# Audio tower on one core: feed-forward norm, row copies, row places and weighted additions spread over more rounds

## The chip, the core and the metric

The kernel is one program on one core of a Trainium2 chip. The metric is device time in microseconds (us): the median of three runs before the change, and one profiled execution beside them. Five engines work at once, each in its own order: PE (TensorE), DVE (VectorE), ACT (ScalarE), POOL (GpSimd) and SP, which here only issues transfers. They meet at semaphores: an instruction waits until a counter has reached a value, and everything behind it on the same engine waits too.

## What is computed

Sixteen audio clips (`B` = 16) become 750 frames (`NF`) of 192 features each (`E`). Then one attention layer and one feed-forward layer with a routed mixture of experts are added on, each behind a layer norm. Cut to what matters:

```python
h = tok(x)                                  # frames, power spectrum, mel, log, DCT, projection: (16, 750, 192)
h = h + attn(layernorm(h))                  # 12 heads of 16, low-rank q, k, v, softmax over 750 keys
h = h + ffn(layernorm(h))

def ffn(x):                                 # xt: (tokens, 192)
    scores = softmax(xt @ gate_w.T)         # 8 experts in 4 groups
    keep the 2 best groups of scores + gate_b, then the 2 best experts idx
    w = scores[idx]
    g_e = swiglu((xt @ W1[e] + B1[e]) * (xt @ W3[e] + B3[e]))
    out = sum over the 2 experts of w * (g_e @ W2[e] + B2[e]) + shared_ffn(xt)
```

## The kernel before, in words

A clip's 750 rows lie on 125 partitions (`TP`), six to a partition (`J`). After a setup that makes the embeddings of all clips, the clips run through a software pipeline. One **body** `b` (0 to 15) holds the feed-forward products of clip `b - 2` and then three **sections**, one for each group of four heads of clip `b`'s attention. A section has 24 **rounds** `k` (`TILES`). Each round has an A tile (scores for the row maximum, for a later round: two matmuls on PE, then one `tensor_reduce` on DVE, line 1107) and a B tile (scores again, less the maximum: two matmuls on PE, then one exponential on ACT, line 899), and on PE one part of the product of the probabilities with V. The tiles go through three PSUM slots in turn, so the B tile of round k cannot begin before DVE has read the A tile of round k - 1, and the A tile of round k not before ACT has done the B tile of round k - 2. Nothing else lets the engines drift apart: PE can run about a round and a half ahead of DVE or ACT.

Other stages of neighbouring clips are put between the rounds by hand. `schedule` lists a section's tiles for PE, with extra F tiles (gate and transposes of the clip before, section 0), R (row counts of the experts, section 1, after round 20) and P tiles (norm, transposes and projections of clip `b + 2`, section 2, the first after round 2). The `att` function of each engine walks this list and calls the small pieces of work ("hooks") at fixed rounds.

The stages that the change touches, for clip m = `b - 1` unless said otherwise:

- **Norm.** DVE makes the statistics in rounds 5 to 8 of section 0 (`ffn_norm`, line 1142). POOL turns them into a scale and an offset `nmr` and signals `rstd2_ready` (line 600). ACT's `ffn_apply` (line 849) writes the normed rows `hn2` in rounds 11 and 12, six instructions of line 857, then fills the repeated columns (line 861, `ln2_ready`). PE's F tiles after round 14 transpose `hn2`. Both `hn2` and `xrow` are parts of the tile `hx`.
- **Row copies.** Behind that, in the same call, ACT writes the high halves of the rows that go to the experts, `xrow` (lines 862 and 864, `rows_hi`). POOL's `low_rows` (lines 681 and 682) waits for `rows_hi` and writes the low halves.
- **POOL's order.** In `body` of the POOL block: `add_attention` of the clip before, `ffn_norm`, `low_rows`, then `gather_rows(b - 2)` (12 indirect loads of expert outputs into `yg`, line 700), `route(b - 1)` (the ranking of the experts, up to `mask_ready`), `add_attention(b, 0)`, `pre_norm(b + 2)`, `scatter_rows(b - 1)` (12 indirect stores of `xrow`, line 692), `add_attention(b, 1)`, `third_parts(b + 2)`.
- **Weighted additions.** DVE's `add_rows(b - 2, step)` (line 1266) waits in step 0 until all 12 loads have landed (`yt_gathered`), and adds the gathered rows times their shares to the result, 12 instructions of line 1274, three in each of rounds 10 to 13 of section 1. The rounds 6 to 9 hold the statistics of `pre_norm(b + 2)`.
- **Row places.** When PE's R tile is there, DVE's `places` (line 1176) works out the places of the rows in 13 small instructions and signals `table_ready` and, at the end, `dest_ready`, for which `scatter_rows` waits.

The last clips have no later sections to lie in: behind body 15 the norm, gate, route and scatter of clip 15 run in a row, written out at the end of each engine's block (the tail).

Of the kernel before, what the change touches and what calls it, by code (L numbers as in the profile page):

```python
# [109 lines left out]
def build(nc, x, melT, dct, w_proj, b_proj, vqT, uqh, vkT, uk, vvT, uv, bqh, bk, bv, muT, mv, gwT, gb,  # L110
# [4 lines left out]
    with ctx:  # L115
# [654 lines left out]
        def _(act):  # L770
# [77 lines left out]
            def ffn_apply(m, step):  # L848

                if step == 0:  # L850
                    act.wait_ge(rstd2_ready, m + 1)
                    wait(act, rows_turned, (U - SH) * m)
                    wait(act, rows_scattered, 192 * m)
                    if m == 0:
                        act.wait_ge(rows_zeroed, 16 * 8)
                for j in range(3 * step, 3 * step + 3):
                    ins = nc.scalar.activation(hn2[:, j, 0:E], hA[:, j, :], ACT.Identity, bias=nmr[:, j:j + 1], scale=rstd[:, 1, j:j + 1])  # L857
                if step == 1:
                    ins.then_inc(ch_dup, 1)
                    act.wait_ge(ch_dup, m + 1)  # L860
                    nc.scalar.activation(hn2[:, :, E:256], hn2[:, :, 128:E], ACT.Copy).then_inc(ln2_ready, 1)
                    nc.scalar.activation(xrow[:, :, 0:128], hn2[:, :, 0:128], ACT.Copy)
                    act.wait_ge(ln2_ready, m + 1)
                    nc.scalar.activation(xrow[:, :, 256:512].rearrange("p j (t c) -> p j t c", t=2)[:, :, :, 0:64],
                                         hn2[:, :, 128:256].rearrange("p j (t c) -> p j t c", t=2), ACT.Copy).then_inc(rows_hi, 1)
# [11 lines left out]
            def att(b, g, tiles, before=None, hold=False):  # L877

                for tile, s in in_slot(tiles):
                    k = tile[1]  # L880
                    if ("F", 0) in tiles and tile[0] == "B":
                        if k in (11, 12):
                            ffn_apply(b - 1, k - 11)
# [77 lines left out]
            for step in range(2):  # L961
                ffn_apply(B - 1, step)
# [3 lines left out]
            gate_exp(B - 1)  # L966
            ffn(B - 1)
# [5 lines left out]
        def _(dve):  # L973
# [202 lines left out]
            def places(m, s):  # L1176

                o = ps[0:TP, 2 * s, 0:(J + 1) * NX].rearrange("p (j e) -> p j e", j=J + 1)
                i = m % 2
# [12 lines left out]
                chq.link(V_.tensor_tensor(picked, onehot[:], place[:, None, :, :].broadcast_to([TP, 2, J, NX]), op=MUL))  # L1192
                chq.link(V_.tensor_reduce(destf[:], picked, axis=AX.X, op=ADD))
                V_.tensor_copy(dest[:, i, :], destf[:].rearrange("p k j -> p (k j)"))
                chq.link(V_.tensor_tensor(picked, onehot[:], sc[:, None, :, :].broadcast_to([TP, 2, J, NX]), op=MUL))
                V_.tensor_reduce(share[:, i, :, :], picked, axis=AX.X, op=ADD).then_inc(dest_ready, 1)  # L1196
                chq.end()

            def att(b, g, tiles, pre=False):

                before = None if (isinstance(b, int) and b == 0 and g == 0) else (b, g - 1) if g > 0 else (b - 1, 2)
                for tile, s in in_slot(tiles):
# [10 lines left out]
                    if kind == "R":  # L1213
                        places(b - 1, s)
                    if kind == "B":
# [3 lines left out]
                        if ("F", 0) in tiles:  # L1219
                            if 5 <= k < 9:  # L1220
                                ffn_norm(b - 1, k - 5)
                            if k in (15, 16):
                                ffn_low(b - 1, k - 15)
                        if pre and 6 <= k < 10:
                            pre_norm(b + 2, k - 6)
                        if ("R", 0) in tiles and b >= 2 and 10 <= k < 14:
                            add_rows(b - 2, k - 10)
# [39 lines left out]
            def add_rows(m, step):  # L1267
# [4 lines left out]
                k, y = step // 2, hBs[m % 2]  # L1272
                for j in range(3 * (step % 2), 3 * (step % 2) + 3):
                    ins = V_.scalar_tensor_tensor(y[:, j, :], yg[:, k, j, :], share[:, m % 2, k, j:j + 1], y[:, j, :], op0=MUL, op1=ADD)  # L1274
                if step == 1:
                    chs.link(ins)
                    chs.end()
                if step == 3:
                    ins.then_inc(y_added, 1)

            def ffn(m):
                chg.begin(m)
                dve.wait_ge(proj_done, 7 * min(m + 4, B))
                for u in range(U):
                    if m == B - 1 and u == 2:
                        places(m, 2)
# [43 lines left out]
            for step in range(4):  # L1330
                add_rows(B - 2, step)
            ffn(B - 1)
            for step in range(4):
# [457 lines left out]
```

## Time and profile before

| what | value |
|---|---|
| runs | 3228.77, 3237.31, 3254.28 us (median 3237.31) |
| profiled execution | 3231.93 us, its span 3230.2 us |
| PE busy | 2781.1 us (86%) |
| DVE busy | 1935.4 us (60%) |
| ACT busy | 1691.2 us (52%) |
| POOL busy | 1177.2 us (36%) |
| granted PE clock, mean of the span | 0.887 of full |
| chain that ended last, by engine | PE 54%; DVE 19%; ACT 9%; issue 7%; DMA 4%; POOL 4% |

The span runs from the first to the last instruction of the profiled execution. Busy PE includes time at half clock, so 86% is not 86% of what PE could do. A timeline row gives the start in us from the start of the span, the busy time, the engine, the line, what is written from what, the shape, and in brackets the idle time before it with what ended it. A row can hold several instructions of one kind (xN).

### The profile page before, as it was taken

How to read it: one execution, taken by the hardware profiler on the slowest of the kernel's cores; microseconds unless marked ns; L12 is line 12 of the kernel's file. 1: busy time of each engine (PE TensorE's matmuls, PEld its weight loads, DVE VectorE, ACT ScalarE, POOL GpSimd, SP SyncE). 2: the span in 40 equal slices, each digit the busy share in tenths (PEclk: the TensorE clock that was granted, in tenths of full speed). 3: DMA queues.
4: the chain of work that ended last, by engine and by line, in shares of the span. 5: the costliest groups of instructions: out<-in, count | busy, mean ns of one | idle time of the engine just before them, and what ended most of it. 6: DMA issues, size and time to landing. Idle time of an engine off the chain costs nothing.

```text
span 3230.2 us, 56875 instructions
## 1 busy us (share of the span) xinstructions
PE 2781.1 (86%) x20625; PEld 1583.1 (49%) x20625; DVE 1935.4 (60%) x3916; ACT 1691.2 (52%) x2547; POOL 1177.2 (36%) x1528
## 2 busy tenths in 40 slices
PE   4867989898998989898998989899998989898924
PEld 2534445545454544545464554545454554545513
DVE  3324766666667575666667565666657575676433
ACT  1113665656565565656465564656565564656612
POOL 2162124351606253250705244160615244243362
PEclk8676999989898998989798898999799998999967
DMA  6325233333342523333342432343342432342212
GB/s 173 116 74 127 56 82 102 86 84 97 80 118 44 140 63 102 85 91 92 78 119 49 125 79 74 104 100 91 73 121 53 133 71 77 95 104 65 67 44 89
DMA packets 271500, 292.62 MB, mean 91 GB/s; under 512 B 67712, under 2 KB 251376, under 8 KB 269232
## 3 DMA queue, kind: packets, MB, share of 16 engines
q1 hardware_dynamic: 223934, 232.98, 27.0%
q0 software_dynamic: 46400, 55.54, 6.9%
q8 instruction: 174, 2.85, 0.4%
q10 hardware_dynamic: 898, 0.47, 0.1%
q14 instruction: 94, 0.77, 0.1%
HBM read 163.64 MB, written 123.95 MB: 89 GB/s over the span
## 4 chain that ended last, share of the span: by engine, by line
PE 54%; DVE 19%; ACT 9%; issue 7%; DMA 4%; POOL 4%; SPq 2%; POOLq 0%; ACTq 0%; DVEq 0%
PE ps L1342 48%; DVE negm L1107 8%; ACT big L899 3%; DMA hx<-xs_scratch 2%; DVE st L1053 2%; PE ps L1429 2%; ACT hx L857 1%; PE ps L1604 1%; ACT rest L810 1%; PE ps L1524 1%; DVE hB L1274 1%; DVE h0t L1274 1%; ACT parts L829 1%; DVE xA L1237 1%; PE ps L1635 1%
## 5 line engine op out<-in xcount | busy, mean ns | idle before, releaser
L1107 DVE TENSOR_REDUCE negm<-ps 125x1 f32<-125x750 f32 x1152 | 1064.4, 934 | 656.2 <-PE ps L1342 645.8
L899 ACT ACTIVATE big<-ps 125x750 f32<-125x750 f32 x1152 | 904.7, 793 | 788.8 <-PE ps L1342 783.7
L1342 PE MATMUL ps<-qs,ks 99*125 99x375 bf16 x2304 | 664.3, 373 | 102.1 <-DVE negm L1107 94.1
L1342 PE MATMUL ps<-ks,qs 96*125 96x375 bf16 x2304 | 638.2, 362 | 94.6 <-ACT big L899 61.5
L1342 PE MATMUL ps<-big,V 125*32 125x188 f32 (+1 forms) x9216 | 636.9, 359 | 2.7
L1342 PEld LDWEIGHTS ps<-qs,ks 99*125 99x125 bf16 x2304 | 245.1, 145 | 471.9 <-DVE negm L1107 230.7
L1342 PEld LDWEIGHTS ps<-ks,qs 96*125 96x125 bf16 x2304 | 312.1, 150 | 262.9 <-ACT big L899 99.5
L593 POOL TENSOR_TENSOR h0t<-h0t,onrm 125x384 f32<-125x384 f32 x48 | 49.6, 1032 | 1023.7 <-DVE onrm L1138 1023.5
L1342 PEld LDWEIGHTS ps<-big,V 125*32 125x32 f32 x9216 | 203.0, 113 | 338.9 <-issue 330.5
L692 POOL DMA_INDIRECT xs_scratch<-hx,dest x192 | 230.7, 1202 | 214.9 <-DVE share L1196 161.2
L700 POOL DMA_INDIRECT parts<-ys_scratch,dest x192 | 243.1, 1266 | 103.0 <-issue 56.7
L1237 DVE TENSOR_TENSOR xA<-ps,h1s 128x384 f32<-128x384 f32 (+2 forms) x208 | 112.8, 542 | 231.8 <-ACT h1s L917 210.3
L619 POOL TENSOR_TENSOR parts<-rest,parts 128x750 bf16<-128x750 f32 x64 | 98.1, 1534 | 315.6 <-ACT parts L829 315.6
L911 ACT ACTIVATE xTs<-ps 128x1024 f16<-128x1024 f16 (+1 forms) x160 | 154.6, 966 | 44.7 <-PE ps L1604 44.4
L1342 PE MATMUL ps<-w2e,ggT 97*128 (+1 forms) x800 | 164.2, 329 | 0.0
L917 ACT ACTIVATE h1s<-ps,wsc 128x384 f32<-128x384 f32 (+2 forms) x208 | 117.6, 566 | 75.5 <-PE ps L1342 75.4
L1342 PE MATMUL ps<-wAh,xTs 128*128 x608 | 148.7, 326 | 0.0
L939 ACT ACTIVATE xA<-xA 128x192 f32<-128x192 f32 (+2 forms) x208 | 74.0, 356 | 140.8 <-DVE xA L1239 140.4
L1342 PEld LDWEIGHTS ps<-w2e,ggT 97*128 97x128 f32 (+1 forms) x800 | 124.9, 189 | 2.9
L1604 PE MATMUL ps<-idh,hx 128*128 128x128 f16 x1216 | 95.0, 220 | 32.9 <-DMA hx<-xs_scratch 30.1
L810 ACT ACTIVATE rest<-ps 128x750 f32<-128x750 f32 x64 | 50.7, 792 | 131.6 <-PE ps L1342 120.8
L612 POOL TENSOR_SCALAR hn<-hn,mvr,rstd 125x192 f32<-125x192 f32 x96 | 104.0, 1090 | 0.1
(225 smaller groups left out, 3716.4 us busy)
## 6 DMA issues: line engine op xcount, KB each, us to landing
hx<-xs_scratch SPq DMA_DIRECT2D x48, 768.0 KB, 10.3
ys_scratch<-parts SPq DMA_DIRECT2D x144, 192.0 KB, 1.9
qs<-qk_scratch SPq DMA_DIRECT2D x288, 93.8 KB, 4.2
ks<-qk_scratch SPq DMA_DIRECT2D x288, 93.8 KB, 5.0
qk_scratch<-parts SPq DMA_DIRECT2D x32, 562.5 KB, 4.8
v_scratch<-vtmp SPq DMA_DIRECT2D x16, 1125.0 KB
V<-v_scratch SPq DMA_DIRECT2D x48, 375.0 KB
h_scratch<-h0t SPq DMA_DIRECT2D x16, 562.5 KB
```

Source lines behind the costliest of these rows:

```text
L612: ins = P_.tensor_scalar(hP[:, j, :], hP[:, j, :], mvr[:, j, 0:1], rstd[:, 0, j:j + 1], SUB, MUL)
L619: P_.tensor_tensor(parts[0:rows, t, 2, :], rest[0:rows, t % 2, :], parts[0:rows, t, 1, :], op=SUB).then_inc(parts_ready, 1)
L692: P_.indirect_dma_start(out=xs_dram[m % 2], out_offset=bass.IndirectOffsetOnAxis(ap=dest[:, m % 2, J * k + j:J * k + j + 1], axis=0), in_= ...
L700: P_.indirect_dma_start(out=yg[:, k, j, :], out_offset=None, in_=ys_dram[m % 2], in_offset=bass.IndirectOffsetOnAxis(ap=dest[:, m % 2, J * ...
L810: nc.scalar.activation(halves(rest[0:rows, t % 2, :]), slot(s, rows), ACT.Copy).then_inc(raw_ready, 1)
L899: nc.scalar.activation(halves(probs[:, i % 2, h, :]), slot(s, TP), ACT.Exp).then_inc(exp_done, 1)
L911: nc.scalar.activation(xTs[:, u % 2, 0:w], ps[:, 4, :].bitcast(fp16)[:, 0:w], ACT.Copy).then_inc(rowsT_ready, 1)
L917: nc.scalar.activation(h1s[0:r, u % 2, 0:w, :], ps[0:r, 2 * (u % 2):2 * (u % 2) + w, 0:2 * I], ACT.Identity, scale=wsc[0:r, 8:9]).then_inc ...
L1107: V_.tensor_reduce(negm[:, n:n + 1], slot(s, TP), axis=AX.XY, op=MAX, negate=True).then_inc(max_done, 1)
L1237: V_.tensor_tensor(hh[0:r, 0:w, :], ps[0:r, f:f + w, 2 * I:4 * I], h1s[0:r, u % 2, 0:w, :], op=MUL).then_inc(hh_ready, 1)
L1342: return nc.tensor.matmul(o, l, r, start=start, stop=stop)
L1604: ins = nc.tensor.transpose(o[:, c0:c0 + 128], hx[:, (n + i) % RING, 128 * k:128 * k + 128], idh[:])
```

## The change

The same instructions run on the same data, at other rounds, and no wait is taken out:

- `ffn_apply` runs in rounds 10, 11 and 12 of section 0, two rows each, instead of three rows each in 11 and 12.
- The two `xrow` copies leave `ffn_apply`. As `high_rows` they run in rounds 19 and 21 of section 0; in the tail they stand behind `gate_exp`.
- `add_rows` has 12 steps of one instruction, in rounds 8 to 19 of section 1, instead of four steps of three in rounds 10 to 13.
- `places` has three parts: up to the table at the R tile, and the rest in rounds 21 and 22.

```diff
 # ACT
-                for j in range(3 * step, 3 * step + 3):
+                for j in range(2 * step, 2 * step + 2):
                     ins = nc.scalar.activation(hn2[:, j, 0:E], hA[:, j, :], ACT.Identity, bias=nmr[:, j:j + 1], scale=rstd[:, 1, j:j + 1])
-                if step == 1:
+                if step == 2:
                     ins.then_inc(ch_dup, 1)
                     act.wait_ge(ch_dup, m + 1)
                     nc.scalar.activation(hn2[:, :, E:256], hn2[:, :, 128:E], ACT.Copy).then_inc(ln2_ready, 1)
+
+            def high_rows(m, step):
+
+                if step == 0:
+                    act.wait_ge(ln2_ready, m + 1)
                     nc.scalar.activation(xrow[:, :, 0:128], hn2[:, :, 0:128], ACT.Copy)
-                    act.wait_ge(ln2_ready, m + 1)
+                else:
                     nc.scalar.activation(xrow[:, :, 256:512].rearrange("p j (t c) -> p j t c", t=2)[:, :, :, 0:64],
                                          hn2[:, :, 128:256].rearrange("p j (t c) -> p j t c", t=2), ACT.Copy).then_inc(rows_hi, 1)
...
-                        if k in (11, 12):
-                            ffn_apply(b - 1, k - 11)
+                        if 10 <= k < 13:
+                            ffn_apply(b - 1, k - 10)
+                        if k in (19, 21):
+                            high_rows(b - 1, (k - 19) // 2)
                         if k == 22:
                             gate_exp(b - 1)
...
             copy_logits(B - 1, 2)
             gate_exp(B - 1)
+            for step in range(2):
+                high_rows(B - 1, step)
             ffn(B - 1)
...
 # DVE
-                        places(b - 1, s)
+                        places(b - 1, s, 0)
...
+                        if ("R", 0) in tiles and PLACE_AFTER < k <= PLACE_AFTER + 2:
+                            places(b - 1, None, k - PLACE_AFTER)
                         if pre and 6 <= k < 10:
                             pre_norm(b + 2, k - 6)
-                        if ("R", 0) in tiles and b >= 2 and 10 <= k < 14:
-                            add_rows(b - 2, k - 10)
+                        if ("R", 0) in tiles and b >= 2 and 8 <= k < 8 + 2 * J:
+                            add_rows(b - 2, k - 8)
...
-                k, y = step // 2, hBs[m % 2]
-                for j in range(3 * (step % 2), 3 * (step % 2) + 3):
-                    ins = V_.scalar_tensor_tensor(y[:, j, :], yg[:, k, j, :], share[:, m % 2, k, j:j + 1], y[:, j, :], op0=MUL, op1=ADD)
+                k, j, y = step // J, step % J, hBs[m % 2]
+                ins = V_.scalar_tensor_tensor(y[:, j, :], yg[:, k, j, :], share[:, m % 2, k, j:j + 1], y[:, j, :], op0=MUL, op1=ADD)
```

On ACT, in section 0 of a body, the rows before the change, from the eleven exponentials of rounds 0 to 10 to the three of rounds 12 to 14:

```order
L899 ACTIVATE big<-ps 125x750 [waits pv_done,b_done] x11
L857 ACTIVATE hx<-h0t,nmr,rstd 125x192 [waits rows_scattered,rows_turned,rstd2_ready]
L857 ACTIVATE hx<-h0t,nmr,rstd 125x192 x2
L899 ACTIVATE big<-ps 125x750 [waits pv_done,b_done]
L857 ACTIVATE hx<-h0t,nmr,rstd 125x192 x3
L861 ACTIVATE hx<-hx 125x6x64 [waits ch_dup]
L862 ACTIVATE hx<-hx 125x6x128
L864 ACTIVATE hx<-hx 125x6x2x64 [waits ln2_ready]
L899 ACTIVATE big<-ps 125x750 [waits pv_done,b_done] x3
```

The same stretch of ACT in the change, from the ten exponentials of rounds 0 to 9 up to the exponential of the gate (the exponentials of the rounds are now line 906, the two copies lines 867 and 869):

```order
L906 ACTIVATE big<-ps 125x750 [waits pv_done,b_done] x10
L857 ACTIVATE hx<-h0t,nmr,rstd 125x192 [waits rows_scattered,rows_turned,rstd2_ready]
...
L861 ACTIVATE hx<-hx 125x6x64 [waits ch_dup]
L906 ACTIVATE big<-ps 125x750 [waits pv_done,b_done] x3
...
L846 ACTIVATE xTs<-ps 8x750 [waits gate_turned,gate_done]
L867 ACTIVATE hx<-hx 125x6x128 [waits ln2_ready]
L906 ACTIVATE big<-ps 125x750 [waits pv_done,b_done] x2
L869 ACTIVATE hx<-hx 125x6x2x64
L906 ACTIVATE big<-ps 125x750 [waits pv_done,b_done]
L875 ACTIVATE sc<-lg 125x48 [waits dest_ready,logits_ready]
```

The copy that signals `rows_hi` moved from ahead of round 12's exponential to ahead of round 21's.

On POOL nothing moves. These are its rows around the wait for `rows_hi`, alike in both kernels:

```order
L603 COPY h0t<-h0t 125x1152
L681 TENSOR_TENSOR hx<-hx 125x6x128 [waits rows_hi]
L682 TENSOR_TENSOR hx<-hx 125x6x64
L700 DMA parts<-ys_scratch,dest 125x192 [waits yt_stored]
L700 DMA parts<-ys_scratch,dest 125x192 x11
L583 TENSOR_TENSOR idle<-idle 1x1 [waits gexp_ready]
```

The 12 loads (line 700, into `yg`, a part of the tile `parts`) stand behind the wait for `rows_hi` before and after.

On DVE, in section 1, the rows of rounds 8 to 12 before the change:

```order
L1053 BN_STATS st<-hn 125x6 x2
L1107 TENSOR_REDUCE negm<-ps 125x1 [waits a_done,ch_pre]
L1057 MEMSET ve 125x6
...
L1107 TENSOR_REDUCE negm<-ps 125x1 [waits a_done]
L1274 SCALAR_TENSOR_TENSOR hB<-parts,share,hB 125x192 [waits yt_gathered]
L1274 SCALAR_TENSOR_TENSOR hB<-parts,share,hB 125x192 x2
L1107 TENSOR_REDUCE negm<-ps 125x1 [waits a_done]
L1274 SCALAR_TENSOR_TENSOR hB<-parts,share,hB 125x192 x3
```

The same place of DVE in the change (the reduce is now line 1116, the addition line 1288):

```order
L1062 BN_STATS st<-hn 125x6 x2
L1288 SCALAR_TENSOR_TENSOR hB<-parts,share,hB 125x192 [waits yt_gathered,ch_pre]
L1116 TENSOR_REDUCE negm<-ps 125x1 [waits a_done]
L1066 MEMSET ve 125x6
...
L1288 SCALAR_TENSOR_TENSOR hB<-parts,share,hB 125x192
L1116 TENSOR_REDUCE negm<-ps 125x1 [waits a_done]
L1288 SCALAR_TENSOR_TENSOR hB<-parts,share,hB 125x192
```

The wait for `yt_gathered` moved from round 10 to round 8, ahead of the reduce of round 9's A tile, and each later round carries one addition.

## Rows read from the trace of the kernel before

**Rows 1.** PE timeline, body 7, section 1: B tiles 10, 13, 23; P transposes.

```profile
1569.91 0.54 PE L1342 MATMUL ps<-qs,ks 99*125 99x375 bf16 x2
...
1576.03 0.54 PE L1342 MATMUL ps<-qs,ks 99*125 99x375 bf16 x2 [1.39 <-DVE negm L1107]
...
1598.48 0.89 PE L1342 MATMUL ps<-qs,ks 99*125 99x375 bf16 x2
...
1607.97 2.71 PE L1429 MATMUL ps<-idf,hn 125*128 125x125 f32 x12
```

**Rows 2.** Windows of body 7: busy us by engine (instructions), PE clock, DMA, GB/s.

```profile
1533.20:1541.20 8.00, 7.36 (x47) 4.65 (x48) 2.52 (x6) 5.59 (x8) 6.88 (x6) 0.62 0.28 94
...
1565.20:1573.20 8.00, 7.30 (x72) 3.42 (x69) 7.93 (x25) 4.78 (x6) 6.90 (x17) 1.00 0.10 29
...
1581.20:1589.20 8.00, 8.00 (x48) 3.22 (x47) 3.93 (x7) 3.00 (x4) 2.27 (x3) 0.50 0.01 2
```

**Rows 3.** POOL timeline: first row of low_rows in bodies 1, 2, 8 and 14.

```profile
452.12 1.64 POOL L681 TENSOR_TENSOR hx<-hx 125x768 f16<-125x768 f32 x1 [4.72 <-ACT hx L864]
...
619.86 1.64 POOL L681 TENSOR_TENSOR hx<-hx 125x768 f16<-125x768 f32 x1 [4.70 <-ACT hx L864]
...
1717.82 1.64 POOL L681 TENSOR_TENSOR hx<-hx 125x768 f16<-125x768 f32 x1 [4.70 <-ACT hx L864]
...
2810.77 1.64 POOL L681 TENSOR_TENSOR hx<-hx 125x768 f16<-125x768 f32 x1 [4.70 <-ACT hx L864]
```

**Rows 4.** PE timeline, section 0 of body 7: A tile of round 14.

```profile
1533.84 0.89 PE L1342 MATMUL ps<-ks,qs 96*125 96x375 bf16 x2 [2.56 <-ACT big L899]
```

**Rows 5.** ACT timeline, section 0 of body 7: second row copy; exponential of round 20.

```profile
1532.28 0.83 ACT L864 ACTIVATE hx<-hx 125x768 f16<-125x768 f32 x1
...
1549.86 0.80 ACT L899 ACTIVATE big<-ps 125x750 f32<-125x750 f32 x1 [0.45 <-PE ps L1342]
```

**Rows 6.** POOL timeline of body 7: low_rows, twelfth load, last of route.

```profile
1533.18 1.64 POOL L681 TENSOR_TENSOR hx<-hx 125x768 f16<-125x768 f32 x1 [4.70 <-ACT hx L864]
...
1552.91 1.21 POOL L700 DMA_INDIRECT parts<-ys_scratch,dest  x1 [0.30 <-issue]
...
1571.95 1.70 POOL L673 TENSOR_TENSOR earlier<-earlier,mask 125x8 bf16<-125x8 bf16 x6
```

**Rows 7.** Timeline of the tail: first and last load (POOL), gate exponential (ACT), additions (DVE).

```profile
3092.54 1.76 POOL L700 DMA_INDIRECT parts<-ys_scratch,dest  x1 [0.20 <-issue]
...
3101.39 0.24 ACT L870 ACTIVATE sc<-lg 125x48 f32<-125x48 f32 x1 [2.30 <-DVE lg L1173]
...
3109.88 1.21 POOL L700 DMA_INDIRECT parts<-ys_scratch,dest  x1 [0.30 <-issue]
...
3113.56 4.80 DVE L1274 SCALAR_TENSOR_TENSOR h0t<-parts,share,h0t 125x192 f32<-125x192 f32 x12 [12.20 <-DMA parts<-ys_scratch,dest]
```

**Rows 8.** DVE timeline, section 1 of body 7: statistics of round 8, additions of round 10.

```profile
1568.27 0.61 DVE L1053 BATCH_NORM_STATS2 st<-hn 125x6 f32<-125x192 f32 x2
...
1571.32 1.09 DVE L1274 SCALAR_TENSOR_TENSOR hB<-parts,share,hB 125x192 f32<-125x192 f32 x3
```

**Rows 9.** The page, costliest groups: the reduce of the A tiles (busy, mean ns, idle before).

```profile
L1107 DVE TENSOR_REDUCE negm<-ps 125x1 f32<-125x750 f32 x1152 | 1064.4, 934 | 656.2 <-PE ps L1342 645.8
```

**Rows 10.** PE timeline, start of body 0: B tiles, rounds without a product with V.

```profile
316.93 0.86 PE L1342 MATMUL ps<-qs,ks 99*125 99x375 bf16 x2 [5.32 <-DMA qs<-mTs]
...
320.76 0.50 PE L1342 MATMUL ps<-qs,ks 99*125 99x375 bf16 x2
```

**Rows 11.** Timeline of body 7 and the next: rows loaded (SP's queue), first transpose (PE).

```profile
1621.58 2.21 SPq L455 DMA_DIRECT2D hx<-xs_scratch  x2
...
1660.04 0.61 PE L1604 MATMUL ps<-idh,hx 128*128 128x128 f16 x8
```

**Rows 12.** PE timeline, section 1 of body 14: B tiles of rounds 10 and 23.

```profile
2846.56 0.54 PE L1342 MATMUL ps<-qs,ks 99*125 99x375 bf16 x2
...
2867.21 0.54 PE L1342 MATMUL ps<-qs,ks 99*125 99x375 bf16 x2
```

## What is predicted

> **What bounds the kernel now.** I read the page first: no engine is full, so the stages have to be looked at one by one. Three views do that: the windows (busy time by stretch), the timelines of PE, DVE, ACT and POOL for one body, and the list of the 16 places where POOL begins `low_rows`, which gives each body's length. I take body 7 as the pattern. In the attention sections PE sets the pace while its clock is full: a tile of two matmuls takes 0.54 us [rows 1]. In rounds 10 to 13 of section 1 DVE is full (7.93 of 8 us [rows 2]) because three additions are put on every reduce. PE then waits, 1.39 us at the worst [rows 1], and from there its granted clock stands at 0.50 of full, which is 1.2 of 2.4 GHz [rows 2], with PE busy all the time. The same tile now takes 0.89 us, and ten rounds take 1598.48 - 1576.03 = 22.45 us, 2.245 us each [rows 1]. The clock comes back only where the P transposes stand in section 2 [rows 1]. That fall is in all twelve bodies 2 to 13; in ten of them it comes within rounds 11 to 16 of section 1, in bodies 10 and 12 near its end. What it costs is seen in the lengths [rows 3]: body 1, which has no additions, lasts 619.86 - 452.12 = 167.74 us, bodies 2 to 13 last (2810.77 - 619.86) / 12 = 182.58 us on the mean, body 7 1717.82 - 1533.18 = 184.64 us [rows 3, 6].
>
> A smaller burst stands in section 0: ACT writes normed rows and copies between two exponentials, PE stands for 2.56 us [rows 4], and the clock falls there too, to a mean of 0.62 over 8 us [rows 2].
>
> **The change part by part.** All instructions stay; only their places change, so I follow what each is waited for by.
>
> *Row copies, and the loads behind them.* Now `rows_hi` is given at 1532.28 + 0.83 = 1533.11 [rows 5], and POOL, which waits for it, ends its twelfth load at 1552.91 + 1.21 = 1554.12 [rows 6]: 21.01 us later, for `low_rows` and twelve loads. From the end of the last load to the landing the tail shows 3113.56 - (3109.88 + 1.21) = 2.47 us, because DVE waits there for nothing else [rows 7]. So the loads are there at 1556.59, and DVE asks for them at 1571.32 [rows 8]: 14.73 us to spare. In the change the second copy runs behind the exponential of round 20, which ends at 1549.86 + 0.80 = 1550.66 [rows 5]; `rows_hi` comes at 1551.49, 18.38 us later. POOL's order is the old one, so the loads wait with it and land at 1551.49 + 21.01 + 2.47 = 1574.97.
>
> *Weighted additions.* The first addition now stands behind the statistics of round 8, at 1568.27 + 0.61 = 1568.88 [rows 8], 2.44 us earlier than before. 14.73 - 18.38 - 2.44 = -6.09: **DVE stands for 6.1 us in every body that has additions.** Both ends of this gap lie in the same stretch of rounds, so a faster section 0 shifts them together. Behind the waiting instruction stands the reduce of round 9's A tile, and for that waits PE's B tile of round 10. It begins at 1574.97 + 0.36 (a third of 1.09 [rows 8]) + 0.93 [rows 9] = 1576.26 instead of 1569.91 [rows 1]. PE has then been idle for some 6 us; 2.56 us [rows 4] and 1.39 us [rows 1] were followed by the half clock, so this will be too. Before, it was the tile of round 13 that began at 1576.03. So the fall comes three rounds early: round 23 begins at 1576.26 + 13 x 2.245 = 1605.45 instead of 1598.48, **+6.97 us**. At half clock DVE has room for its single additions (0.36 + 0.93 of 2.245 us), so that the spreading itself brings nothing here.
>
> What ends the half clock decides this term. In body 7 PE was busy without a gap (8.00 of 8 us) at 0.50 [rows 2], and it took the transposes to end it [rows 1]; at the start of body 0, with no products with V between, it ended 3.9 us after the tiles began [rows 10]. The Trainium skill (TensorE: Matmul & The Clock Gate, Part 1, What's actually happening) says it otherwise: "the default state is throttled, and activity releases the throttle", so steady work after the stall would bring the clock back. By that rule section 1 ends about where it does now, by the rows 6.97 us later; the trace of body 7 doesn't bear the rule out for this mixture of tiles.
>
> *Norm.* The two copies (0.83 us each) leave the burst, and the exponential of round 10 (0.80 us) moves behind the wait for `nmr` [rows 5]: ACT is through 0.86 us earlier. If PE's shorter gaps keep the clock up, more is won: 0.62 over 8 us is 6.1 us at half clock, worth at most 6.1 x (1 - 0.54 / 0.89) = 2.4 us [rows 1, 2]. The ends are 0, since a gap of 1.39 us was enough for the fall in section 1 [rows 1], and 3.3; between them I take **-2.0 us**. The copies in rounds 19 and 21 lie in ACT's idle time (0.45 us before round 20 alone [rows 5]).
>
> *Row places.* The same instructions; `dest_ready` comes two rounds later, some 4.5 us. POOL is late anyway: `route` ended at 1571.95 + 1.70 = 1573.65 [rows 6] and now ends about 18.4 us later, at 1592. PE's R tile, behind round 20, is then at about 1576.26 + 10 x 2.245 = 1598.7, so it doesn't wait. What waits is the scatter and with it SP's loading of rows, some 9 us later than 1621.58, against a first use at 1660.04 [rows 11]; even 10 us of flight leave room. I cost this at nothing; if that cover were gone, the price would be a few us a body.
>
> *Tail.* Here nothing hides the move. The copies now follow the gate's exponential: 3101.39 + 0.24 + 2 x 0.83 = 3103.29, and 21.01 us later the loads of the clip before are issued, at 3124.30 instead of 3111.09 [rows 7]. `route` of the last clip, the scatter and all expert products stand behind them: **+13.2 us.**
>
> **The sum.** A body of the changed kernel lasts 184.64 + 6.97 - 2.0 = 189.6 us, 7.0 over the mean of 182.58, since those that lose the clock later now lose it as early as all: 12 x 7.03 = +84.4. Body 14 keeps its clock now (0.54 us tiles to round 23 [rows 12]). It will get the stall (B tile of round 10 6.35 us late), 13 rounds of 2.245 instead of 20.65 us in all [rows 12], and a section 2 that begins at half clock, (1607.97 - 1598.48) x (1 - 0.54 / 0.89) = 3.7 [rows 1]: 6.35 + 29.19 - 20.65 + 3.7 - 2.0 = +16.6. Body 15 the same, and its section 2 has no transposes between the rounds: between 0 and 24 x 2 x (0.89 - 0.54) = 16.8 more [rows 1], I take half, +25.0. Body 1 gains 2.0. Together 84.4 + 16.6 + 25.0 + 13.2 - 2.0 = +137 us. The profiled execution took 3231.9 us, 5 us under the median and within the runs: **3369 us.**
>
> **Rivals.** *The clock returns within section 1.* The trace of body 0 speaks for it [rows 10], the ten long falls against it. Two rounds at half, eleven at body 14's mean of 20.65 / 13 = 1.59 us: round 23 begins at 1598.2, section 2 at full clock (-3.7), norm -2.0: 178.7 us a body, 12 x -3.9 = -47; bodies 14 and 15 +5.7 each, tail +13, body 1 -2: 3207 us. The Trainium skill's rule above would have it so.
>
> *The additions don't wait, and the spreading does what the change says* (faster). This needs the loads 6.1 us sooner at round 8, for instance loads that don't stand behind `low_rows`; from that point the clock would hold as in body 1. A body is then 167.74 + 12 x 0.36 - 2.0 = 170.1 us: 12 x -12.5 = -150, bodies 1, 14 and 15 -6, tail +13: 3089 us. Against it stands POOL's order, which the change leaves alone.
>
> *The half clock outlasts the P transposes*, say by ten rounds: 10 x (2.245 - 1.59) x 12 = +79, 3448 us. Every fall in a section 1 ends at transposes now, so little speaks for it.
>
> **How the numbers follow.** Forecast 0.76, return of the clock 0.11, no wait 0.07, longer fall 0.06. The forecast's own range: norm 0 to 3.3 over 15 bodies (+30, -20), 0.5 us on the landing over 14 bodies (7), body 15 (8): 3334 to 3414. To hold 8 in 10 I go down to bodies that sometimes get the clock back and a little up: 3295 to 3415. A measurement tells about 1% from no change (32 us). Slower than that 0.83 (the forecast, the longer fall, a little of the return), within 0.09 (most of the return), faster 0.08 (no wait and a little of the return).
>
> **What would show it.** Right: DVE idle for about 6 us before the first addition (now line 1288), released by the loads' DMA, in bodies 2 to 15; PE idle as long, the clock at 0.50 from round 10 on to the P transposes; bodies of 189 to 190 us; the first of the twelve tail loads 13 us later. Wrong: additions that begin without a wait, a clock of 1.00 through rounds 12 to 20, or bodies under 182 us.

## The result, and the profile after

Four runs of the changed kernel took 3331.34 to 3343.84 us, median 3335.81, beside 3239.23 us for the kernel before on the same chip: a ratio of 1.0297, 95% interval 1.0251 to 1.0344. The change makes the kernel 3% slower. The profiled execution took 3333.51 us with a span of 3331.7 us, 101.5 us more than the span before; the forecast was +137.

The page of the changed kernel: PE's busy line, the granted clock in 40 slices, the chain, and two groups (busy, mean ns | idle before, releaser):

```profile
PE 2842.3 (85%) x20625; PEld 1584.8 (48%) x20625; DVE 1942.2 (58%) x3916; ACT 1688.0 (51%) x2547; POOL 1159.7 (35%) x1528
...
PEclk8676999979897979989797989979797989979857
...
PE 53%; POOL 12%; DVE 10%; ACT 9%; issue 8%; DMA 6%; SPq 2%; POOLq 0%; DVEq 0%; ACTq 0%
...
L1116 DVE TENSOR_REDUCE negm<-ps 125x1 f32<-125x750 f32 x1152 | 1066.7, 934 | 648.3 <-PE ps L1357 637.3
...
L681 POOL TENSOR_TENSOR hx<-hx 125x768 f16<-125x768 f32 x16 | 26.3, 1643 | 322.0 <-ACT hx L869 322.0
```

The reduces take as long as before [rows 9]. POOL's share of the chain went from 4% to 12%, and `low_rows` now stands 322 us for ACT's second copy. DVE's list of waits (us in total, times, longest) shows what that delays:

```profile
DVE h0t L1288 <- DMA parts<-ys_scratch,dest: 67.9, 8, 24.9
DVE hB L1288 <- DMA parts<-ys_scratch,dest: 64.5, 8, 22.7
```

The two longest are the tail's. The other 14 are bodies 2 to 15: (67.9 - 24.9 + 64.5 - 22.7) / 14 = 6.06 us each. Body 7 on POOL, then DVE, then PE, then two windows, in section 0 and behind the wait (stretch, length, busy time of PE, PEld, DVE, ACT and POOL, granted clock, DMA share, GB/s):

```profile
1548.99 1.36 POOL L598 TENSOR_TENSOR rstd<-ve,neghalf 125x6 f32<-125x6 f32 x1 [5.15 <-DVE ve L1071]
1571.60 1.65 POOL L681 TENSOR_TENSOR hx<-hx 125x768 f16<-125x768 f32 x1 [19.73 <-ACT hx L869]
1574.33 1.29 POOL L700 DMA_INDIRECT parts<-ys_scratch,dest  x1 [0.21 <-issue]
...
1591.08 1.21 POOL L700 DMA_INDIRECT parts<-ys_scratch,dest  x1 [0.30 <-issue]
```

```profile
1588.41 0.60 DVE L1062 BATCH_NORM_STATS2 st<-hn 125x6 f32<-125x192 f32 x2
1594.59 0.42 DVE L1288 SCALAR_TENSOR_TENSOR hB<-parts,share,hB 125x192 f32<-125x192 f32 x1 [5.57 <-DMA parts<-ys_scratch,dest]
1594.92 0.93 DVE L1116 TENSOR_REDUCE negm<-ps 125x1 f32<-125x750 f32 x1
```

```profile
1588.70 0.54 PE L1357 MATMUL ps<-qs,ks 99*125 99x375 bf16 x2
1595.91 0.89 PE L1357 MATMUL ps<-qs,ks 99*125 99x375 bf16 x2 [5.90 <-DVE negm L1116]
...
1633.38 0.89 PE L1357 MATMUL ps<-ks,qs 96*125 96x375 bf16 x2
...
1634.69 2.49 PE L1444 MATMUL ps<-idf,hn 125*128 125x125 f32 x12
1637.01 0.49 PE L1357 MATMUL ps<-ks,qs 96*125 96x375 bf16 x2
```

```profile
1552.00:1560.00 8.00, 6.85 (x60) 3.52 (x60) 3.66 (x4) 7.08 (x13) 0.00 (x0) 1.00 0.15 51
1600.00:1608.00 8.00, 8.00 (x47) 3.59 (x40) 5.14 (x9) 2.41 (x4) 7.21 (x13) 0.50 0.01 2
```

The loads are issued behind the copy, DVE stands 5.57 us for them, PE 5.90 us, and the tile goes from 0.54 to 0.89 us until the P transposes: the granted clock is 0.50 (1.2 of 2.4 GHz) with PE busy without a gap. Section 0 of body 7 has the full clock now (before 0.62 [rows 2]).

Bodies are compared from one start of line 598 (the norm on POOL, which the change doesn't move) to the next. First rows of the kernel before (bodies 2, 7, 14, 15, tail), then of the changed one (bodies 2, 14, 15, tail):

```profile
612.27 1.36 POOL L598 TENSOR_TENSOR rstd<-ve,neghalf 125x6 f32<-125x6 f32 x1 [5.14 <-DVE ve L1062]
1525.60 1.37 POOL L598 TENSOR_TENSOR rstd<-ve,neghalf 125x6 f32<-125x6 f32 x1 [5.15 <-DVE ve L1062]
2803.19 1.36 POOL L598 TENSOR_TENSOR rstd<-ve,neghalf 125x6 f32<-125x6 f32 x1 [5.15 <-DVE ve L1062]
2953.17 1.36 POOL L598 TENSOR_TENSOR rstd<-ve,neghalf 125x6 f32<-125x6 f32 x1 [5.14 <-DVE ve L1062]
3083.31 1.36 POOL L598 TENSOR_TENSOR rstd<-ve,neghalf 125x6 f32<-125x6 f32 x1 [2.60 <-DVE ve L1062]
```

```profile
612.70 1.36 POOL L598 TENSOR_TENSOR rstd<-ve,neghalf 125x6 f32<-125x6 f32 x1 [5.14 <-DVE ve L1071]
2863.30 1.37 POOL L598 TENSOR_TENSOR rstd<-ve,neghalf 125x6 f32<-125x6 f32 x1 [5.15 <-DVE ve L1071]
3029.77 1.36 POOL L598 TENSOR_TENSOR rstd<-ve,neghalf 125x6 f32<-125x6 f32 x1 [5.14 <-DVE ve L1071]
3172.27 1.36 POOL L598 TENSOR_TENSOR rstd<-ve,neghalf 125x6 f32<-125x6 f32 x1 [2.60 <-DVE ve L1071]
```

| stretch | before, us | after, us | difference | forecast |
|---|---|---|---|---|
| start and body 1 | 612.27 | 612.70 | +0.4 | -2.0 |
| bodies 2 to 13 | 2190.92 | 2250.60 | +59.7 | +84.4 |
| body 14 | 149.98 | 166.47 | +16.5 | +16.6 |
| body 15 | 130.14 | 142.50 | +12.4 | +25.0 |
| tail, to the end of the span | 146.89 | 159.43 | +12.5 | +13.2 |

### The profile page after: what moved, and what is told of

Same layout as the page of the kernel before. It is cut to its first block, busy times and chain, and to the rows that moved or that the text cites. A ratio compares the mean times of both kernels' runs of the same rounds, so it can differ in the third digit from the quotient of the medians.

```text
span 3331.7 us, 56903 instructions
## 1 busy us (share of the span) xinstructions
PE 2842.3 (85%) x20625; PEld 1584.8 (48%) x20625; DVE 1942.2 (58%) x3916; ACT 1688.0 (51%) x2547; POOL 1159.7 (35%) x1528
## 4 chain that ended last, share of the span: by engine, by line
PE 53%; POOL 12%; DVE 10%; ACT 9%; issue 8%; DMA 6%; SPq 2%; POOLq 0%; DVEq 0%; ACTq 0%
PE ps L1357 49%; POOL parts L700 6%; DVE negm L1116 4%; ACT big L906 3%; DMA hx<-xs_scratch 2%; DMA parts<-ys_scratch,dest 2%; PE ps L1619 1%; DMA h_scratch<-h0t 1%; ACT hx L857 1%; ACT rest L810 1%; DVE st L1062 1%; ACT parts L829 1%; PE ps L1650 1%; DVE xA L1252 1%; PE ps L1444 1%
## 5 line engine op out<-in xcount | busy, mean ns | idle before, releaser
L1357 PE MATMUL ps<-qs,ks 99*125 99x375 bf16 x2304 | 696.8, 389 | 138.0 <-DVE negm L1116 128.5
L1357 PE MATMUL ps<-ks,qs 96*125 96x375 bf16 x2304 | 664.0, 375 | 84.3 <-ACT big L906 41.3
L1357 PE MATMUL ps<-big,V 125*32 125x188 f32 (+1 forms) x9216 | 665.6, 373 | 2.7
L1357 PEld LDWEIGHTS ps<-qs,ks 99*125 99x125 bf16 x2304 | 254.1, 150 | 525.6 <-issue 284.2
L1357 PEld LDWEIGHTS ps<-ks,qs 96*125 96x125 bf16 x2304 | 321.7, 155 | 270.9 <-ACT big L906 85.6
L700 POOL DMA_INDIRECT parts<-ys_scratch,dest x192 | 233.9, 1218 | 102.7 <-issue 56.7
L681 POOL TENSOR_TENSOR hx<-hx 125x768 f16<-125x768 f32 x16 | 26.3, 1643 | 322.0 <-ACT hx L869 322.0
```

Source lines behind the costliest of these rows:

```text
L700: P_.indirect_dma_start(out=yg[:, k, j, :], out_offset=None, in_=ys_dram[m % 2], in_offset=bass.IndirectOffsetOnAxis(ap=dest[:, m % 2, J * ...
L1357: return nc.tensor.matmul(o, l, r, start=start, stop=stop)
```

## The experiments

Theory: the loads stand behind `rows_hi`, DVE waits for them, and the gap costs the clock. Rivals: the wait is a mere delay; the loss lies in the additions, the norm or the places. Ratios are to the kernel before on the same chip, with 95% intervals. "Bodies" is the mean of bodies 2 to 13 in the profiled execution (before 182.58, after 187.55).

### Undoing the wait

**Loads first.** On POOL `gather_rows` goes ahead of `low_rows`, in the bodies and in the tail:

```diff
-                    low_rows(b - 1)
                 if b >= 2:
                     gather_rows(b - 2)
                 if do_ffn:
+                    low_rows(b - 1)
                     route(b - 1)
```

> The changed kernel, but POOL issues the twelve loads ahead of low_rows, in every body and in the tail. My theory (the loads stand behind rows_hi, DVE waits 5.6 us for them at round 8, and that gap costs the clock): the loads no longer wait for rows_hi, the first addition doesn't wait, and section 1 keeps the full clock. A body then lasts body 1's 167.4 + 12 x 0.36 for the additions = 171.7 us instead of 187.55 on the mean: 12 x -15.9 = -190; body 14 -20, body 15 -16, tail -16.5 (the loads no longer stand between rows_hi and route): 3333.5 - 242 = about 3092 us. Rival 1 (the wait is only a delay, the single additions at full clock cost it anyway at round 8): 14 bodies x -5.6 and the tail -16.5: about 3239 us. Rival 2 (the clock falls later, as in the kernel before): bodies of 182.6 - 3.3 = 179.3 us, about 3183 us. Rival 3 (loads aren't what sets the body): 3317 to 3333 us.

3055.08 us, 0.9459 (0.9382 to 0.9537); bodies 168.10; the tail 3037.8 - 2894.51 = 143.3 us. POOL in body 7 of this kernel:

```profile
1443.95 1.29 POOL L700 DMA_INDIRECT parts<-ys_scratch,dest  x1 [0.22 <-issue]
...
1461.62 1.21 POOL L700 DMA_INDIRECT parts<-ys_scratch,dest  x1 [0.30 <-issue]
1463.46 1.64 POOL L681 TENSOR_TENSOR hx<-hx 125x768 f16<-125x768 f32 x1 [0.63 <-ACT hx L869]
```

The first addition on DVE, and a window of section 1 behind it:

```profile
1480.91 0.66 DVE L1288 SCALAR_TENSOR_TENSOR hB<-parts,share,hB 125x192 f32<-125x192 f32 x1
```

```profile
1490.80:1500.80 10.00, 8.11 (x76) 3.86 (x75) 9.69 (x25) 4.78 (x6) 3.61 (x4) 1.00 0.01 2
```

All loads fit into time in which POOL stood for the copy, and `low_rows` still has to wait 0.63 us for it. No body waits for loads, and the clock is 1.00 through sections 0 and 1 in eleven of bodies 2 to 13. A body is 19.45 us shorter than in the changed kernel, over three times the 6.06 us of the wait: the rest is the clock. All three rivals fall. My 3092 us were 37 too high, as they charged a body 4.3 us for the additions: it lasts 168.10 us, hardly more than body 1 of the changed kernel without additions (167.40).

**Copies early.** POOL's order and the tail stay as in the change.

```diff
-                        if k in (19, 21):
-                            high_rows(b - 1, (k - 19) // 2)
+                        if k in (13, 14):
+                            high_rows(b - 1, k - 13)
```

> The changed kernel with its two row copies in rounds 13 and 14 of section 0 instead of 19 and 21; POOL's order and the tail as in the change. My theory: rows_hi comes about 9 us sooner, more than the 5.6 us that DVE waits, so the first addition doesn't wait and the clock holds: bodies of about 171.7 us, body 14 -20, body 15 -16, tail unchanged: about 3108 us. If the two copies there make ACT so late that PE stands in section 0 and its clock falls, up to 2.4 us a body comes back: 3145 us. Rival 1 (the wait is only a delay): 14 x -5.6: 3255 us. Rival 2 (clock falls later, as before the change): 3199 us. Rival 3 (the place of the copies doesn't matter): 3333 us.

3074.33 us, 0.9496 (0.9413 to 0.9579); bodies 169.58; DVE waits for loads only in the tail, which lasts 159.1 us as in the change. Bodies 5 and 9 still lose the clock, behind a gap of 1.36 us. The other end of the same chain gives the same result in the bodies, so it is the chain and not POOL's order by itself.

**Copies in between.**

```diff
-                        if k in (19, 21):
-                            high_rows(b - 1, (k - 19) // 2)
+                        if k in (17, 19):
+                            high_rows(b - 1, (k - 17) // 2)
```

> The changed kernel with the row copies in rounds 17 and 19 instead of 19 and 21: rows_hi about 4.2 us sooner, so DVE still waits, but 1.4 us instead of 5.6 us. It tells the wait apart from the clock. Theory A (what PE's gap costs is mainly the clock, and a small gap is followed by the half clock as the 1.39 us were in the kernel before): bodies 4.2 us shorter, 183.4 us, 3333.5 - 14 x 4.2 = about 3275 us. Theory B (a gap that small keeps the clock): bodies of about 170 us, 3333.5 - 12 x 17.5 - 35 = about 3090 us. In between if it falls in some bodies only.

3315.28 us, 1.0185 (1.0122 to 1.0247); bodies 186.50. The expected wait missed; ACT, then DVE in body 7 of this kernel:

```profile
1571.62 0.83 ACT L867 ACTIVATE hx<-hx 125x768 f16<-125x768 f32 x1
...
1576.26 0.82 ACT L869 ACTIVATE hx<-hx 125x768 f16<-125x768 f32 x1
```

```profile
1601.33 0.43 DVE L1288 SCALAR_TENSOR_TENSOR hB<-parts,share,hB 125x192 f32<-125x192 f32 x1 [4.11 <-DMA parts<-ys_scratch,dest]
```

The second copy comes behind the gate copy of line 846 and starts 19.06 us after the norm on POOL (1557.20), against 1570.69 - 1548.99 = 21.70 in the changed kernel: 2.6 us sooner, not 4.2, and the wait is 4.11 us. So this run says nothing of a small gap. The mean wait of the 14 bodies is (56.9 - 24.7 + 51.4 - 22.9) / 14 = 4.34 us by DVE's list of waits, 1.72 less than in the change, and a body is 1.05 us shorter: with the clock still lost, less wait gives no more than itself.

**Tail back.** In ACT's tail:

```diff
+            for step in range(2):
+                high_rows(B - 1, step)
             for i in range(2):
                 prep_tile(B - 1, i, i)
             copy_logits(B - 1, 2)
             gate_exp(B - 1)
-            for step in range(2):
-                high_rows(B - 1, step)
```

> The changed kernel with the tail's two row copies back directly behind the norm, ahead of the transposes and the gate's exponential; everything else as in the change. My theory: the tail's loads start 13.35 us sooner, and nothing hides it: 3333.5 - 13.3 = about 3320 us, with the tail from ffn_norm to the end at 146 instead of 159.4 us. Rival (the tail is set by something else, as the gate's exponential through route): no change, 3333 us.

3315.42 us, 1.0263 (1.0180 to 1.0346). The interval overlaps the change's, so the whole time alone can't show it; the tail does: 3298.9 - 3151.15 = 147.75 instead of 159.43 us, 11.7 of the 13.3 us expected.

### One part alone, on the kernel before

**Copies late alone.** Only the two copies leave `ffn_apply`, as `high_rows`; norm, additions, places and tail as before.

```diff
+                        if k in (19, 21):
+                            high_rows(b - 1, (k - 19) // 2)
```

> The kernel before with one edit: the two row copies go to rounds 19 and 21 of section 0 (norm in two steps, places and additions as before, tail as before). My theory: the loads land about 18.4 us later against 14.7 us to spare at the additions of round 10, so DVE waits about 3.7 us there, the clock falls at round 11 or 12 instead of 13 and the bodies are 1 to 3 us longer; body 14 loses the clock too (+14), body 15 about +10; the burst in section 0 without the copies gives back up to 1.7 us a body: 3237 + 24 + 24 - 12 = about 3270 us (3245 to 3295). Rival (copies late cost nothing, the loss of the change is in its other parts): 3237 - 15 x 1.7 = about 3212 us, and no wait of DVE for the loads.

3277.1 us, 1.0125 (1.0040 to 1.0210); bodies 185.06, bodies 14 and 15 13.2 and 11.1 us longer. DVE's waits:

```profile
DVE hB L1283 <- DMA parts<-ys_scratch,dest: 47.7, 8, 22.7
DVE h0t L1283 <- DMA parts<-ys_scratch,dest: 37.3, 8, 12.2
```

Less the tail's two: (47.7 - 22.7 + 37.3 - 12.2) / 14 = 3.58 us each, where 3.65 was worked out from the rows of before (18.38 - 14.73). Moving two copies of 0.83 us is enough to make the kernel slower, by 1.3%.

**Additions alone.** With the change's `add_rows`, and nothing else of it:

```diff
-                        if ("R", 0) in tiles and b >= 2 and 10 <= k < 14:
-                            add_rows(b - 2, k - 10)
+                        if ("R", 0) in tiles and b >= 2 and 8 <= k < 8 + 2 * J:
+                            add_rows(b - 2, k - 8)
```

> The kernel before with one edit: the weighted additions one to a round in rounds 8 to 19, not three to a round in rounds 10 to 13. Norm, row copies and places as before. My theory: rows_hi comes early as before, so the loads land about 12 us ahead of round 8 and nothing waits; without the burst DVE never falls behind and section 1 keeps the full clock. A body is then that of the run with the loads first (168.1 us) plus the 3.3 us that the old norm costs in section 0: 171.4 instead of 182.58; 12 x -11.2 = -134, bodies 14 and 15 about as before: 3237 - 134 = about 3103 us. Rival (with the old norm's half clock in section 0, or with DVE's added work in rounds 8 to 19, the clock falls in section 1 anyway): 3210 to 3240 us.

3179.81 us, 0.9787 (0.9736 to 0.9839); bodies 176.88. Neither theory nor rival: no body waits for loads, but ten of bodies 2 to 13 lose the clock in section 1. Five (2, 4, 5, 6 and 8) lose it behind a gap of 1.60 to 1.66 us, four later (3, 10, 12 and 13), behind the row places, body 11 earlier. PE in body 8 of this kernel, where it falls:

```profile
1739.18 0.54 PE L1341 MATMUL ps<-qs,ks 99*125 99x375 bf16 x2 [1.66 <-DVE negm L1107]
...
1740.48 0.60 PE L1341 MATMUL ps<-qs,ks 99*125 99x375 bf16 x2
...
1742.42 0.89 PE L1341 MATMUL ps<-qs,ks 99*125 99x375 bf16 x2
```

Ahead of that gap DVE splits the maxima of the scores (four small instructions, 1.7 us busy), and the addition of that round stands on top. Bodies 10 and 13 pass a gap of 1.66 us there with the clock up and lose it at the row places, which are still in one burst here (see places in one burst again).

**Norm alone.** Additions, places and the tail's order as before.

```diff
-                        if k in (11, 12):
-                            ffn_apply(b - 1, k - 11)
+                        if 10 <= k < 13:
+                            ffn_apply(b - 1, k - 10)
+                        if k in (13, 14):
+                            high_rows(b - 1, k - 13)
```

> The kernel before with one edit: the norm in three steps in rounds 10 to 12 of section 0, and its two row copies behind them in rounds 13 and 14 (early enough for the loads); additions three to a round as before. My theory: section 0 keeps the full clock, 3.3 us shorter in 15 bodies, and section 1 loses the clock in its burst as before: 3237 - 49 = about 3188 us, bodies 2 to 13 at 179.3 us. If the copies in rounds 13 and 14 hold ACT up so that the clock falls, 3237 - 15 x 0.9 = 3224 us. Rival (what section 0 gains is given back at the burst in section 1): 3237 us.

3245.32 us, 1.0018 (0.9989 to 1.0047); bodies 180.60. My number was wrong and the rival right in the sum: bodies 2 to 13 are 2.0 us shorter, but the burst of additions still costs the clock, now in bodies 14 and 15 too (162.02 us instead of 149.98, 137.45 instead of 130.14).

**Places alone.** With the change's `places`, and nothing else of it:

```diff
-                        places(b - 1, s)
+                        places(b - 1, s, 0)
...
+                        if ("R", 0) in tiles and PLACE_AFTER < k <= PLACE_AFTER + 2:
+                            places(b - 1, None, k - PLACE_AFTER)
```

> The kernel before with one edit: the row places in three parts, the second and third one and two rounds behind the R tile. dest_ready comes some 4.5 us later; the scatter and SP's row loads have more room than that. My theory: no change, 3237 us within 10 us, PE's wait for the loaded rows (62.9 us in all before) unchanged. Rival (the scatter is late for PE's products, or places alone change DVE's load enough to keep the clock): a difference of over 1%, up to 5 us a body, 3160 or 3310 us.

3207.36 us, 0.9942 (0.9894 to 0.9990): a small gain, between my "no change" and the rival's 1%; bodies 180.51. PE's wait for the loaded rows is 62.3 us, as expected. Bodies 7 and 8 (173.13 and 171.17 us) have the clock back up, or never lost it, when the places come, and keep it; in the kernel before bodies 10 and 12 came there with the clock up and lost it. How much of the gain is the places' and how much the chance of the earlier falls stays open.

### One part undone, on the version with the loads first

**Additions in bursts again**, with the `add_rows` of before:

```diff
-                        if ("R", 0) in tiles and b >= 2 and 8 <= k < 8 + 2 * J:
-                            add_rows(b - 2, k - 8)
+                        if ("R", 0) in tiles and b >= 2 and 10 <= k < 14:
+                            add_rows(b - 2, k - 10)
```

> The version with the loads first, with the weighted additions back in bursts of three in rounds 10 to 13. Norm and row places stay spread, copies in rounds 19 and 21, nothing waits for the loads. Theory: the burst alone costs section 1 its clock, as it did in the run with the norm alone (bodies 2 to 13 at 180.6 us): 3055 + 12 x 12.5 + some 20 for bodies 14 and 15 = about 3225 us. Rival (any one burst is forgiven while the rest is spread): about 3060 us.

3189.65 us, 0.9862 (0.9812 to 0.9912); bodies 180.02, bodies 14 and 15 unharmed (146.29 and 127.46 us), which the expected 20 us were for. The burst alone costs the clock (in bodies 6 and 8 for a few rounds only), and 11.9 us a body.

**Norm in two steps again**, three rows each; the copies stay in rounds 19 and 21.

```diff
-                        if 10 <= k < 13:
-                            ffn_apply(b - 1, k - 10)
+                        if k in (11, 12):
+                            ffn_apply(b - 1, k - 11)
```

> The version with the loads first, with the norm back in two steps of three rows in rounds 11 and 12 of section 0; the two copies stay in rounds 19 and 21. Theory A (the parts are independent: section 1 keeps the clock, the norm costs 1.5 to 3.3 us in section 0): 3055 + 15 x 2.4 = about 3090 us. Theory B (the falls in section 1 of the run with the additions alone, 8.8 us a body over the loads-first version, hang on the old norm): about 3150 to 3180 us.

3066.03 us, 0.9491 (0.9443 to 0.9539); bodies 168.14. Spreading the norm brings nothing that can be measured here: section 0 keeps its clock in eleven of 15 bodies without it, so theory A's 1.5 to 3.3 us for the norm are not there either. What cleared most of section 0 is that the copies left the burst: in copies late alone, with the same two steps, the clock holds there in ten of 15 bodies, in the kernel before in none.

**Places in one burst again**, with the `places` of before:

```diff
-                        places(b - 1, s, 0)
+                        places(b - 1, s)
...
-                        if ("R", 0) in tiles and PLACE_AFTER < k <= PLACE_AFTER + 2:
-                            places(b - 1, None, k - PLACE_AFTER)
```

> The version with the loads first, with the row places back in one burst behind the R tile (round 20 of section 1). Theory A (as the forecast had it, the split of the places is worth nothing): 3055 us within 10. Theory B (the burst of 2.9 us on DVE costs the clock there, which comes back at the P transposes): four rounds at 2.245 instead of 1.59 us and 3.7 us in section 2, some 6 us a body, 3055 + 14 x 6 = about 3140 us; that would also explain why the run with the places alone was 0.6% faster and the one with the additions alone fell late in section 1.

3097.01 us, 0.9559 (0.9484 to 0.9633); bodies 171.34, 3.2 us more. The intervals of this run and of the loads-first run overlap, so the time alone can't show a loss. PE in body 5 of this kernel, behind the places:

```profile
1184.79 0.54 PE L1350 MATMUL ps<-qs,ks 99*125 99x375 bf16 x2 [1.09 <-DVE negm L1116]
...
1186.56 0.88 PE L1350 MATMUL ps<-qs,ks 99*125 99x375 bf16 x2
```

Between the two theories: the burst leaves this gap in all ten of bodies 2 to 13 that reach it with the clock up, and three of them (3, 5 and 12) lose the clock there; bodies 4 and 9 lost it earlier, behind a gap of 1.31 or 1.32 us as in the run with the loads first, and that part of the 3.2 us isn't the places'. In the four profiled executions with the places in one burst in which a body reaches them with the clock up (before, additions alone, norm alone and this one), 10 of 21 such bodies lose it at the gap of 1.09 us. Where the places are split, none of 49 such bodies has a gap over 0.5 us or a fall right behind them.

**The rounds in which DVE has other work left out**, the version that came out best:

```diff
+            ADD_AT = (7, 8, 10, 11, 12, 13, 14, 16, 17, 18, 19, 20)
...
-                        if ("R", 0) in tiles and b >= 2 and 8 <= k < 8 + 2 * J:
-                            add_rows(b - 2, k - 8)
+                        if ("R", 0) in tiles and b >= 2 and k in ADD_AT:
+                            add_rows(b - 2, ADD_AT.index(k))
```

> The version with the loads first, with the twelve additions in rounds 7, 8, 10 to 14 and 16 to 20: none in round 9 (five aggregates on DVE) and none in round 15 (the split of the maxima, 1.5 us on DVE). It should take the gap of 1.31 us that PE has behind round 15 down to about 0.9 us, and with it the fall of the clock in the body that still had one. Theory: 0 to 15 us faster than the version with the loads first: 3040 to 3055 us. Rival (DVE's additions are late elsewhere, at the R tile in round 20): 3055 to 3075 us.

3037.66 us, 0.9396 (0.9356 to 0.9435); bodies 167.53. The gap behind the split of the maxima, on PE in body 7 of this kernel:

```profile
1513.26 0.54 PE L1359 MATMUL ps<-qs,ks 99*125 99x375 bf16 x2 [0.99 <-DVE negm L1116]
```

It is 0.99 us instead of 1.31, and no body from 2 to 13 loses its clock in sections 0 and 1; with the loads first it was one of twelve. This is 6% faster than the kernel before. The interval overlaps that of the loads first, so a gain over it isn't shown.

## Why the prediction was right, and where it was off

**Copies, loads, wait: right.** 6.09 us were forecast, 6.06 on the mean of 14 bodies and 5.57 in body 7 measured. In body 7 the chain from `rows_hi` (1570.69 + 0.83) to the end of the last load took 20.77 instead of 21.01 us, the landing 2.30 instead of 2.47. Loads first, copies early and copies late alone show the chain from three sides.

**Half clock from round 10 to the P transposes: right in eleven of bodies 2 to 13, and its price too high.** A body was to last 189.6 us; nine last 186.15 to 188.18, bodies 2 and 5 191.35 and 192.05, body 3 178.84: the sum is 59.7 instead of 84.4 us. So the time came out at the lower end of the forecast's own range, 3334 to 3414 us. In body 7 most of the difference is the norm's term. In body 3 the clock came back eight rounds later, within section 1, as the first rival had it, at nearly the rival's 178.7 us; the rival counted two slow rounds, so this fit is partly chance. PE there, at the return:

```profile
867.44 0.84 PE L1357 MATMUL ps<-ks,qs 96*125 96x375 bf16 x2
...
869.31 0.49 PE L1357 MATMUL ps<-ks,qs 96*125 96x375 bf16 x2
```

The Trainium skill's rule that activity releases the throttle (TensorE: Matmul & The Clock Gate, Part 1, What's actually happening) is what this body and body 15 do; body 7, busy for 8.00 of 8 us at 0.50 and slow until the transposes, doesn't bear it out for the other eleven. The return in body 0, told as 3.9 us, is 320.76 - 316.93 = 3.83 us [rows 10].

**Norm, -2.0 us: off in size.** From line 598 to the statistics of round 8 body 7 took 1568.27 - 1525.60 = 42.67 us before [rows 8] and takes 1588.41 - 1548.99 = 39.42: -3.25, at the upper end of the range. In bodies 1, 2 and 5 the clock of section 0 still falls, some 10 us later, to 0.69 or 0.70 over 10 us, so body 1 gained 0.3 us (167.73 to 167.40) and not 2.0. The cause that the sum named, the copies' leaving, is borne out (copies late alone, norm in two steps again); the three steps beside it bring nothing measurable.

**Body 15, +25.0: the term that was furthest off.** +12.4. The sum had 3.7 + 8.4 = 12.1 us of half clock in section 2, up to the middle of its rounds; the full clock came back with the second B tile of that section:

```profile
3103.24 0.89 PE L1357 MATMUL ps<-qs,ks 99*125 99x375 bf16 x2
3105.05 0.54 PE L1357 MATMUL ps<-qs,ks 99*125 99x375 bf16 x2
```

From the B tile of round 23 of section 1 to the tail (line 598) body 15 takes 3172.27 - 3101.02 = 71.25 us, 3083.31 - 3013.59 = 69.72 before: 1.5 us instead of 12.1. Most of the rest of the miss is in rounds 10 to 23 of section 1, 24.09 us instead of 17.06 before: +7.0, where the sum had 29.19 - 20.65 = +8.5, as the A tiles of this section end on the way.

**Body 14, +16.6:** +16.5, though its norm and its wait were not those of the sum, so the fit is partly chance. **Tail, +13.2:** +12.5, of which the tail back gives 11.7.

**Places, nothing: right for this kernel.** PE's wait for the loaded rows at line 1619 is 62.1 us in all, 62.9 before. But the sum looked at the scatter only. With the clock up, their burst on DVE makes PE stand 1.09 us, and that costs some bodies the clock (places in one burst again).

**"The spreading itself brings nothing here": right, because the clock was already lost.** The rival without a wait was priced at 3089 us; with the loads first it measured 3055. What the change was worth is there as soon as the loads don't stand behind the copy: the late copies turn a gain of 5% into a loss of 3%.

## What to carry to other kernels

Before moving a small instruction later, follow its semaphore to the engine that waits for it and list what stands behind that wait, transfers above all: here two copies of 0.83 us held up twelve loads on another engine, and a 6 us wait cost 19 us a body because the matmul clock went with it. One cure was a change of order on the waiting engine, not a removal; copies early is the other. Bursts on an engine that feeds PE should be cleared together: the additions spread alone gave 2%, the norm alone nothing, places alone 0.6%, and all with the loads first 5%.

## What was not expected of the hardware

The same gap is followed by either clock. PE in body 7, then in body 10 of the version with the loads first, at the same round:

```profile
1493.20 0.54 PE L1357 MATMUL ps<-qs,ks 99*125 99x375 bf16 x2 [1.31 <-DVE negm L1116]
...
1494.50 0.54 PE L1357 MATMUL ps<-qs,ks 99*125 99x375 bf16 x2
```

```profile
1995.22 0.78 PE L1357 MATMUL ps<-qs,ks 99*125 99x375 bf16 x2 [1.32 <-DVE negm L1116]
...
1997.44 0.89 PE L1357 MATMUL ps<-qs,ks 99*125 99x375 bf16 x2
```

Body 7 keeps the clock, body 10 loses it and is 8.9 us longer (175.81 us). The gap is 1.31 or 1.32 us in all of bodies 2 to 13 of this run, and body 10 alone loses the clock. The forecast had read 1.39 us [rows 1] as enough for a fall; a gap of that size is followed by one in some places only. What tells the two apart stays open: the Trainium skill (TensorE: Matmul & The Clock Gate, Part 1, What's actually happening) says that the chip's watch on PE runs on freely and doesn't restart with the kernel, so that the same gap can meet it at another point. That fits, but no run here shows it. The length of a fall varies too: body 3 and body 7 of the changed kernel have nearly the same gap (5.98 and 5.90 us) and the same tiles behind it. Last, the first start of line 598 lies between 435 and 461 us in the fourteen profiled executions, ahead of all that the edits touch, so bodies compare better than whole times.
